# Decoder layer on one core: ScalarE's function tables loaded by hand from shared sets, router weights by tanh

## What was changed

The router's two weights, 1/(1+e^d) and e^d/(1+e^d) for the difference d of the two best logits, become 0.5 + 0.5 tanh(-d/2) and 0.5 - 0.5 tanh(-d/2). ScalarE's instruction for them now comes ahead of `exp_top` in its step, and three VectorE instructions become two.

```diff
+EXP, EXP_LN = "exp_and_others", "natural_log_exp_and_others"
+SILU_SIN, GELU = "silu_and_others", "gelu_and_others"
...
             n = [0]
+            loaded = [None]
+
+            def table(name):
+
+                if loaded[0] != name:
+                    nc.scalar.preload_act_table_set(name)
+                loaded[0] = name
...
             def silus(b):
+                table(SILU_SIN)
                 act.wait_ge(xz_ps, 2 * b + 1)
...
             def softplus(b):
 
+                table(EXP)
                 act.wait_ge(ssm_ps, 2 * b + 1)
...
             def decays(b, u):
 
+                table(EXP)
...
+            table(EXP)
             act.wait_ge(ld_cols, 16)
...
+            table(EXP)
             act.wait_ge(s4_small, 1)
...
                 if b == 0:
 
+                    table(SILU_SIN)
                     act.wait_ge(s4_sin_in, 1)
                     A(sv[4], sv[4], ACT.Sin, scale=TWO_PI)
...
+                    table(SILU_SIN)
                     act.wait_ge(s4_th_in, 1)
...
             def exp_top(t):
 
+                table(EXP_LN)
                 act.wait_ge(top_ready, t + 1)
...
             def log_sums(t):
 
+                table(EXP_LN)
                 act.wait_ge(ssum_ready, t + 1)
...
             def exponents(t, k):
+                table(EXP_LN)
                 act.wait_ge(ebias_ready, t + 1)
...
                     A(hT[:, :], TT[:, 0, 0:T], ACT.Identity, scale=col("ffn_g"), bias=col("ffn_b")).then_inc(hT_ready, 1)
+                    table(GELU)
                     for f in range(FT):
...
                 for e in HIDDEN.get(i, ()):
+                    table(GELU)
                     if e >= 2:
...
                     count(g - 1)
+                for b, i in tails_at(g):
+                    if i == 5:
+
+                        table(GELU)
+                        act.wait_ge(wexp_in, b + 1)
+                        A(wtop[:, :, 1], wtop[:, :, 0], ACT.Tanh, scale=-0.5).then_inc(wexp_out, 1)
                 if k == 1 and 1 <= t <= B * R:
                     exp_top(t - 1)
-                for b, i in tails_at(g):
-                    if i == 5:
-
-                        act.wait_ge(wexp_in, b + 1)
-                        A(wtop[:, :, 1], wtop[:, :, 0], ACT.Exp).then_inc(wexp_out, 1)
...
                     dve.wait_ge(wexp_out, b + 1)
-                    link(TS(wtop[:, :, 2], wtop[:, :, 1], 1.0, None, ALU.add))
-                    link(nc.vector.reciprocal(wtop[:, :, 2], wtop[:, :, 2]))
-                    link(TTN(wtop[:, :, 3], wtop[:, :, 1], wtop[:, :, 2], ALU.mult))
+                    link(TS(wtop[:, :, 2], wtop[:, :, 1], 0.5, 0.5, ALU.mult, ALU.add), False)
+                    link(TS(wtop[:, :, 3], wtop[:, :, 1], -0.5, 0.5, ALU.mult, ALU.add))
```

## The program it belongs to

```python
xc = jax.nn.silu(xc)                                   # Mamba
dt = jax.nn.softplus(dt_raw @ w_dt.T + b_dt)
A_bar = jnp.exp(dt_t[:, :, None] * A[None])
...
topv, topi = jax.lax.top_k(scores, K_TOP)              # cross attention, 4 heads, K_TOP = 32
probs = jax.nn.softmax(topv, axis=-1)
attn = jnp.zeros_like(scores).at[bi, hi, ti, topi].set(probs)
attn_mean = attn.mean(axis=1)
...
h = jax.nn.gelu(h @ W1 + b1, approximate=False) @ W2 + b2
...
probs = jax.nn.softmax(logits, axis=-1)                # experts
topk_w, topk_idx = jax.lax.top_k(probs, TOP_K)         # TOP_K = 2
topk_w = topk_w / jnp.sum(topk_w, axis=-1, keepdims=True)
h = jax.nn.gelu(xf @ w1[e].T + b1[e], approximate=False)
out = out + w_dense[:, e:e + 1] * (h @ w2[e].T + b2[e])
```

## Where the time went without the edit

| | |
|---|---|
| Time, median of 3 | 765.28 us (764.5 to 765.97) |
| Profiled execution: its own time, its span | 766.29 us, 764.3 us |
| VectorE (DVE) busy | 603.5 us (79%) |
| TensorE (PE) busy | 510.2 us (67%) |
| ScalarE (ACT) busy | 403.7 us (53%) |
| GpSimd (POOL) busy | 146.1 us (19%) |
| Chain that ended last, by engine | DVE 48%, PE 25%, ACT 12%, issue 9%, POOL 3% |
| Mean granted clock of TensorE | 0.837 |

### Its profile

One profiled execution on the slowest core, in us unless ns is written; L12 is line 12 of the kernel. 1 busy time (PEld: TensorE's weight loads), 2 busy tenths in 40 slices (PEclk: granted clock), 3 DMA queues, 4 the chain that ended last, 5 costly groups with the idle time before them and its releaser, 6 DMA issues.

```text
span 764.3 us, 8538 instructions
## 1 busy us (share of the span) xinstructions
PE 510.2 (67%) x2610; PEld 383.1 (50%) x2610; DVE 603.5 (79%) x1965; ACT 403.7 (53%) x662; POOL 146.1 (19%) x143
## 2 busy tenths in 40 slices
PE   2246458446766874584776879857978827695596
PEld 1134336335555542252553667734756726575386
DVE  3989999989988698798969898789897787654322
ACT  1729534236133253667457597477688473940152
POOL 0432013323010000231303313124013024100100
PEclk9758658779789996667697989998989968899689
DMA  7100000000007000000100000100000000000000
GB/s 251 51 0 1 0 0 1 0 0 1 0 4 258 0 1 1 0 1 1 32 2 0 1 0 1 41 0 1 2 0 1 8 0 1 1 1 8 0 1 7
DMA packets 6749, 13.07 MB, mean 17 GB/s; under 512 B 2237, under 2 KB 5418, under 8 KB 6314
## 3 DMA queue, kind: packets, MB, share of 16 engines
q1 hardware_dynamic: 6698, 12.48, 5.1%
HBM read 11.81 MB, written 0.52 MB: 16 GB/s over the span
## 4 chain that ended last, share of the span: by engine, by line
DVE 48%; PE 25%; ACT 12%; issue 9%; POOL 3%; DMA 1%; SPq 1%; DVEq 1%; POOLq 0%; ACTq 0%
DVE cand L1313 6%; PE M L1024 6%; DVE big L1389 6%; PE TT L1013 6%; DVE big L1125 5%; DVE big L1131 4%; DVE big L1118 4%; PE M L936 3%; DVE shared L1105 3%; DVE cand L1328 2%; ACT att L647 2%; PE S L862 2%; ACT big L617 2%; DVE top L1332 2%; POOL rstd L378 2%
## 5 line engine op out<-in xcount | busy, mean ns | idle before, releaser
L862 PE MATMUL S<-ctxT,QT 97*128 97x512 f32 (+1 forms) x256 | 113.4, 592 | 43.6 <-ACT big L617 32.5
L1313 DVE MAX8 cand<-big 128x8 f32<-128x57 f32 (+1 forms) x896 | 126.4, 202 | 1.2 <-ACT big L617 1.2
L862 PEld LDWEIGHTS S<-ctxT,QT 97*128 97x128 f32 x256 | 53.3, 218 | 105.3 <-issue 62.2
L785 PE MATMUL S<-early,sel 96*128 96x256 bf16 x128 | 25.7, 340 | 90.0 <-DVEq L1133 61.5
L547 ACT ACTIVATE big<-big,a_neg 128x255 f32<-128x255 f32 x128 | 52.1, 494 | 49.6 <-DVEq L1107 49.6
L795 PE MATMUL M<-big,ident 128*128 128x256 f32 x256 | 75.9, 463 | 3.1 <-DVE big L1131 3.1
L1013 PE MATMUL TT<-x2T,moe_w 128*128 128x256 f32 x256 | 70.4, 424 | 10.6 <-ACT shared L683 10.2
L1125 DVE TENSOR_TENSOR_SCAN big<-big 128x1024 f32<-128x1024 f32 x32 | 71.7, 2283 | 3.4 <-ACT big L547 1.2
L683 ACT ACTIVATE shared<-TT,cols 128x256 f32<-128x256 f32 x128 | 52.2, 472 | 35.3 <-PE TT L1013 34.9
L1024 PE MATMUL M<-moe_w,shared 128*128 128x128 f32 x512 | 64.1, 283 | 9.2 <-DVEq L1490 8.5
L1389 DVE SCALAR_TENSOR_TENSOR big<-big,top,att 128x1601 f32<-128x1601 f32 x32 | 58.9, 1883 | 13.1 <-ACT att L647 11.8
(11 more groups left out here) (254 smaller groups left out, 942.7 us busy)
## 6 DMA issues: line engine op xcount, KB each, us to landing
moe_w<-in_moe_w SPq DMA_DIRECT2D x2, 2048.0 KB
ctxT<-in_ctxT SPq DMA_DIRECT2D x4, 600.4 KB
wts<-in_wts SPq DMA_DIRECT2D x1, 1444.0 KB, 8.1
dft<-in_dft SPq DMA_DIRECT2D x1, 768.0 KB, 10.4
rows<-in_rows SPq DMA_DIRECT2D x1, 644.5 KB, 10.4
xs_<-in_x SPq DMA_DIRECT2D x1, 512.0 KB, 4.4
V<-in_conv SPq DMA_DIRECT2D x1, 512.0 KB, 8.9
idft<-in_idft SPq DMA_DIRECT2D x1, 512.0 KB, 11.7
```

The source lines that it names most:

```text
L862: mm(S[:, 512 * q:512 * q + w], QT[:, k, r * P:(r + 1) * P], ctxT[:, b % 2, 512 * q:512 * q + w], start=True, stop=True).then_inc(s_ps, 1)
L1313: link(nc.vector.max(cand[:, g % 2, q, :], s[:, t % 2, k, q * SEG:end]), q == NSEG - 1)
```

## Expected

VectorE was taken to bound the Mamba part and be fullest in the attention steps, waiting once a tile for a ScalarE chain. Gains of 10 (loads) + 2 (router) - 2 (later exp) = 10 us gave 755.3 us, between 749 and 761.

## On the chip

Faster: a run takes 0.51% less time than it did.

| | before | changed |
|---|---|---|
| Time, median of 5 | 765.28 us | 760.85 us (760.62 to 762.4) |
| Profiled execution: its time, its span | 766.29, 764.3 us | 760.85, 758.9 us |
| Ratio, 95% interval | | 0.9949 (0.9932 to 0.9965) |
| ACT busy | 403.7 us | 379.1 us |
| DVE busy | 603.5 us | 602.3 us |

The kernel became faster by 4.4 us; 10 us had been forecast. The time is inside the range and less than half of the forecast gain came.

A forecast was written before the change was run, and what follows sets the result against it.

The forecast's parts named there:

- which loads count: Mamba part and attention tiles: loads fall from 48 to 29; Mamba's two or so worth nothing, only waiting tiles gain.
- the size of the saved waits: First probabilities in attention tiles: VectorE's five waits, 11.8 us in all, each shrink by 2.0 us, 10 us together.
- the router's product: Router's two-number product in the chain, 2.81 us: it goes, the next addition is held instead; 1 us gained, twice, 2 us.
- GpSimd's sum holds it: Router in the attention steps: its tiny product takes 2.81 us probably because GpSimd's sum holds it up.
- 2 - 2: Router's part of the sum: 2 us gained by its product going, 2 us lost by exp of the largest behind tanh.
- exp behind tanh: Exp of the largest stands behind tanh and a formerly hidden load, three times; VectorE's 2.0 us wait may grow by 2 us.

## Looking back

### Why the prediction had the right direction and over twice the gain

The forecast was 755.3 us, from a gain of 10 us (10 for the table loads, 2 for the router's arithmetic, 2 lost by the later exp). The time fell from 765.28 to 760.85 us.

**The main cause of the gain.** It is the two table loads a tile that exp and ln no longer need between the queries' copy and the first probabilities, where VectorE waits for these. With the tables changed alone and the router as before, the ratio to the kernel before was 0.9948, against 0.9949 for the whole change. VectorE's wait for the probabilities fell from 11.8 to 5.4 us. With the loads put back in all eight tiles it was 13.7 us and the kernel took 770.71 us, against 766.69 for the kernel before on that chip (in its trace it was 1.8 us behind the kernel before at the last tile's masks; 2.7 us more came behind them, where two waits for TensorE's products were 2.9 us longer).

**Right: which loads count.** 48 loads became 29, and ScalarE's busy time fell by 24.6 us, but only the loads behind which VectorE stood idle count. Of the 19 loads, two were in the Mamba part, two at the router of the last batch, and 15 in the tiles, where one of 16 stays, ahead of the first. At the end of the Mamba part, 255 us in, the changed kernel was ahead by 0.1 us. The last batch's router shows the same: VectorE's wait for the router's weights of the last batch fell from 7.66 to 5.76 us, and its next wait, for the first expert's product, grew from 1.55 to 3.31 us.

**Wrong: the size of the saved waits.** This is the step that failed. The forecast took 2.0 us in each of five waiting tiles and tested the product, 10 us, only against the total of the waits, 11.8. But the waits were unequal: 5.40, 1.00, 0.21, 0.90 and 4.27 us. A tile can gain no more than its own wait, and no more than the 2.4 us that the chain became shorter. Taking the smaller of the two for each gives 2.4 + 1.0 + 0.2 + 0.9 + 2.4 = 6.9 us; the waits fell by 6.4, so this term of the sum was 3.6 us too large. The profile's row (11.8 us, 5 times, longest 5.4) was enough to see it: the four others had 6.4 us together, and four gains of 2.0 us could not come out of them.

**Wrong: the router's product.** The 2.81 us product of two small tensors was to be worth 2 us in all. It went, and the next small instruction, a comparison and product of 8 columns, took 2.94 us in its place, held to the same moment. In the changed kernel (the tile view of the router's weights, ns as minimum, median, maximum):

```profile
L1489 DVE TENSOR_SCALAR oh<-iota,lidf,wtop x8: 277/286/2943, 445.7 to 727.4; 128x8 f32<-128x8 f32 x8
```

The hold follows the moment, not the instruction. GpSimd's addition of two 128x1601 tensors runs at that moment. In tile 6, before and changed (start us, length us):

```profile
558.55 3.02 POOL L492 TENSOR_TENSOR avg<-big 128x1601 f32<-128x1601 f32 x1 [6.46 <-DVE big L1389]
558.78 2.80 DVE L1465 TENSOR_TENSOR wtop<-wtop 128x2 f32<-128x2 f32 x1
...
552.76 3.02 POOL L495 TENSOR_TENSOR avg<-big 128x1601 f32<-128x1601 f32 x1 [6.51 <-DVE big L1412]
552.86 2.94 DVE L1489 TENSOR_SCALAR oh<-iota,lidf,wtop 128x8 f32<-128x8 f32 x1
```

The held instruction starts 0.1 to 0.2 us after GpSimd's and ends within 0.03 us of it, in all three such places of both traces. In the last batch, with no GpSimd instruction at that moment, the same product took 0.17 us. The forecast's guess that GpSimd's sum holds it fits; no run moved that sum. With the router's weights put back as before, arithmetic and order both, the ratio to the kernel before was 0.9948 against 0.9949: the router's part was worth nothing in all, within some 2 us. The forecast's 2 - 2 says the same, but by luck, since neither 2 came.

**Half right: exp behind tanh.** 2 us of new waiting were allowed. VectorE's wait for exp of the largest grew from 2.0 to 2.4 us only, with the two loads behind it gone or put back alike. The rest of the move's cost would fall on the probabilities, which come later in the same chain: with the loads put back VectorE waited 1.35 and 0.66 us longer for them in tiles 4 and 6, with the loads gone not at all.

**Not foreseen: part of the gain was given back.** The forecast had no term for TensorE's clock. At the last tile's masks the changed kernel was ahead by 7.96 us (6.4 from the waits; the rest contains 1.6 us for which VectorE had waited for the first batch's FiLM products, and no longer did). At the addition behind the last batch's GELU block it was ahead by 4.93 us. Two waits of VectorE for TensorE grew: that for the experts' products in the third batch from 1.95 to 3.42 us, that for the second GELU product from 7.22 to 8.84 us. In both TensorE did the same matmuls longer at its lower clock: 16 of them took 3.75 us (granted clock 0.50) instead of 2.02 (1.00), and 3.67 us (0.53) instead of 2.05 (1.00). TensorE had stood idle for some microseconds ahead of them in both kernels; what differed is when the clock came back (0.90 granted in the 2.2 us ahead of the experts' matmuls before the change, 0.50 in the 1.9 us ahead of them with it). With unread matmuls put into three of TensorE's idle stretches, the granted clock was 1.00 from 680 to 725 us, where it had been 0.74 from 685 to 725, and the kernel with the change took 756.08 us, the kernel without it 765.16: 9.1 us apart instead of 4.4.

Not all of these 4.7 us is the gain that had been lost: in the trace of the filled kernel without the change two waits for TensorE's products were 2.8 us longer than without fillings. The wait for the second GELU product was then 5.2 us in both, so the 1.6 us given back there were the clock's, as the fillings show. The other wait, for the experts' products, stayed at 3.4 us in the filled changed kernel; that its 1.5 us are the clock's is read from the durations and the granted clock alone.

And neither is a fixed price of the change. Of ten traces, only those of the kernel before and of the kernel with the loads put back in tiles 1 and 8 have 1.95 us at the experts' products, the other eight 3.3 to 3.4; and of the six traces without fillings only that of the changed kernel has 8.8 us at the second GELU product, the others 7.2.

**Still open.** The loads put back in tiles 1 and 8 alone cost 0.5 us by the ratios, in tiles 2 to 7 alone 1.5 us, each with an uncertainty of over 2 us, in all eight 7.7 us, though VectorE's waits for the probabilities rose by 5.4, 4.2 and 8.3 us. The executions of the two partial kernels spread over 6 and 9 us, so that their medians say little. Where the lower clock fell differed from trace to trace: the last 16 matmuls of the Mamba part took 3.69 us in one, 5.38 in the kernel before and the changed one, 6.65 in another. No run here pins it down, so how much of the 4.4 us is the change and how much the clock is not shown to the microsecond.

### To carry to other kernels

A total of waits is not a budget to divide by their number: list them one by one, and take for each the smaller of the wait and of what the chain in front gets shorter. What several table functions cost is read from the wait that ends behind their loads, not from the busy time, and the first look is for a set that serves the functions that follow each other. When TensorE runs in bursts between waits, a gain ahead of them can be lost to its clock; check the durations of the same matmuls before and after, in more than one trace of each if there are any.

### What the runs showed of the hardware

A table load took 1283 ns in every case, whether of the sets for exp and ln, silu and sin, or GELU and tanh. Where the next activation had nothing else to wait for, it began 0.01 us after the load.

A product of 128x2 numbers on VectorE took 2.80 us instead of 0.17, and an instruction on 128x8 took 2.94 us instead of 0.28, when it started 0.1 to 0.2 us behind a GpSimd addition of 128x1601, and ended together with it.

The same 16 matmuls of 128x128 took 2.05 us or 3.67 us, and 8 of 128x256 1.99 or 3.78 us, at the two levels of the granted clock (2.4 and 1.2 GHz). Twelve unread matmuls, 5.35 us, in place of 5.9 us of standing still, ended 0.8 us ahead of this block, and all of it then ran at the higher one. Six, 2.75 us, that ended 12 us ahead of the experts' 16 matmuls did not keep these from taking 3.65 us. The kernel before got no faster by such fillings (765.16 us); with the change, the ratio to the kernel before went from 0.9949 to 0.9879 by them.
